# Attention over four head groups: key transfers of a new group spread over three steps, and the copy of the maxima's rows moved ahead of the last early maximum

### What is the reference?

```python
q, k, v = (hidden_states @ W.T for W in (Wq, Wk, Wv))     # shortened
q = q * cos + rotate_half(q) * sin
k = k * cos + rotate_half(k) * sin
...
mem_out = einsum(q_feat, memory) / denom                  # elu features, linear memory
scores = jnp.einsum('bhqd,bhkd->bhqk', q, k) * scale
attn = jnp.einsum('bhqk,bhkd->bhqd', jax.nn.softmax(scores, axis=-1), v)
g = jax.nn.sigmoid(gate)
combined = g * mem_out + (1.0 - g) * attn
return combined.transpose(0, 2, 1, 3).reshape(B, S, H) @ Wo.T
```

### Which lines change?

SyncE no longer issues the six key transfers of a new group together at the end of the last step of a group. It issues two in each of the three following steps, each behind a wait for a count of weighted values: the first of a pair when three, the second when seven rounds of the running step's values are done. On VectorE seven early maxima in place of eight stand between the tile of maxima and the copy of the rows; the eighth follows the copy. `EARLY` itself, and with it TensorE's order of instructions and its waits, stays.

```diff
--- before.py
+++ after.py
@@ -1265,9 +1265,9 @@
                     src = q_dram[part, g * HPG * HD:(g + 1) * HPG * HD, col:col + BLOCK].rearrange("(h r) n -> r h n", r=HD)
                     e.dma_start(QS[b][HD * i:HD * (i + 1)], src).then_inc(s_q[b], 16)
 
-            def load_keys(g):
-                for i, part in enumerate(K_PARTS):
-                    src = k_dram[part, g * HPG * HD:(g + 1) * HPG * HD, :].rearrange("(h r) n -> r h n", r=HD)
+            def load_keys(g, rows=range(6)):
+                for i in rows:
+                    src = k_dram[K_PARTS[i], g * HPG * HD:(g + 1) * HPG * HD, :].rearrange("(h r) n -> r h n", r=HD)
                     e.dma_start(KS[g % 2][HD * i:HD * (i + 1)], src).then_inc(s_k[g % 2], 16)
 
             def store_max(b, st):
@@ -1302,8 +1302,11 @@
                 if st + 3 < STEPS:
                     e.wait_ge(s["pv"], (st + 1) * 16)
                     load_queries(st + 3)
-                    if st % BLOCKS == BLOCKS - 1 and st // BLOCKS + 2 < HGROUPS:
-                        load_keys(st // BLOCKS + 2)
+                    g, third = (st + 1) // BLOCKS + 1, (st + 1) % BLOCKS
+                    if st + 1 >= BLOCKS and g < HGROUPS and third < 3:
+                        for i in range(2):
+                            e.wait_ge(s["pv"], (st + 1) * 16 + 3 + 4 * i)
+                            load_keys(g, range(2 * third + i, 2 * third + i + 1))
 
         def pe(e):
             ln_pe(e)
@@ -1650,11 +1653,11 @@
                 nc.vector.reciprocal(rden, rawT.rearrange("p (i n) -> p i n", n=VW)[:, :, HD]).then_inc(s["rden"], 1)
 
             def turn(m, r):
-                maxima(m, range(EARLY if r else 0, 64), r % 3)
+                maxima(m, range(EARLY - 1, 64), r % 3)
                 if r >= 2:
                     denominators(m - 2)
                 largest(m, r % 3)
-                maxima(m + 1, range(EARLY), (r + 1) % 3)
+                maxima(m + 1, range(EARLY - 1), (r + 1) % 3)
                 rows(m, r % 3)
 
 
@@ -1668,7 +1671,7 @@
             link(nc.vector.tensor_scalar(omg, gp, -1.0, 1.0, ALU.mult, ALU.add))
             maxima(0, range(4 * FEAT, 64), 0)
             largest(0, 0)
-            maxima(1, range(EARLY), 1)
+            maxima(1, range(EARLY - 1), 1)
             rows(0, 0)
 
             v.wait_ge(s["comb"], TILES)
@@ -1677,7 +1680,7 @@
                                     ALU.mult).then_inc(s["mden"], 1)
             for m in range(1, STEPS - 1):
                 turn(m, m)
-            maxima(STEPS - 1, range(EARLY, 64), (STEPS - 1) % 3)
+            maxima(STEPS - 1, range(EARLY - 1, 64), (STEPS - 1) % 3)
             denominators(STEPS - 3)
             largest(STEPS - 1, (STEPS - 1) % 3)
             rows(STEPS - 1, (STEPS - 1) % 3)
```

### What does the profiler show before the change?

How to read it: one execution, slowest core, us unless ns; L and a number is a source line. 1 busy time by engine, 2 the same in 40 slices (tenths; PEclk the granted TensorE clock), 3 DMA queues, 4 the chain that set the end, 5 groups by cost and what they waited for, 6 DMA issues and landing times.

```text
span 1378.8 us, 32205 instructions
## 1 busy us (share of the span) xinstructions
PE 1262.7 (92%) x13816; PEld 675.0 (49%) x13816; DVE 1037.0 (75%) x2202; ACT 704.1 (51%) x929; POOL 234.6 (17%) x289
## 2 busy tenths in 40 slices
PE   6899889899989588689999999999999999999977
PEld 5454677765448354273444444444344444444254
DVE  7465641864565669699999989999899999997074
ACT  3212012242220334646777777777677777777932
POOL 2421030115000439332000000000000000000012
PEclk9999999999999799699999999999999999999998
DMA  9699054034964004630000040000400000000011
GB/s 344 212 369 379 1 200 175 18 110 150 380 260 145 1 1 134 132 55 2 14 14 2 13 60 14 14 2 14 59 14 2 14 14 14 14 2 2 2 62 62
DMA packets 48783, 119.80 MB, mean 87 GB/s; under 512 B 12444, under 2 KB 41214, under 8 KB 44286
## 3 DMA queue, kind: packets, MB, share of 16 engines
q1 hardware_dynamic: 47108, 112.55, 24.8%
q0 software_dynamic: 1536, 5.24, 1.2%
HBM read 103.92 MB, written 13.65 MB: 85 GB/s over the span
## 4 chain that ended last, share of the span: by engine, by line
PE 80%; DVE 10%; issue 3%; ACT 3%; DMA 2%; POOL 1%; SPq 1%; DVEq 0%; ACTq 0%; POOLq 0%
PE psum L1371 16%; PE psum L1434 15%; PE psum L1410 15%; PE psum L456 6%; PE psum L571 5%; PE psum L472 3%; PE psum L516 3%; DVE area L1629 3%; PE psum L1043 2%; PE psum L538 2%; PE psum L861 2%; ACT area L1556 1%; PE psum L440 1%; PE psum L271 1%; PE psum L872 1%
## 5 line engine op out<-in xcount | busy, mean ns | idle before, releaser
L1629 DVE TENSOR_REDUCE area<-psum 128x1 f32<-128x512 f32 x1024 | 646.4, 686 | 55.4 <-PE psum L1371 43.7
L1556 ACT ACTIVATE area<-psum 128x1024 f32<-128x1024 f32 x512 | 497.2, 1022 | 178.5 <-PE psum L1410 177.5
L1371 PE MATMUL psum<-area 96*32 96x512 bf16 (+1 forms) x3856 | 379.2, 383 | 21.5 <-DVE area L1629 8.5
L1410 PE MATMUL psum<-area 99*32 99x512 bf16 x4096 | 321.4, 381 | 2.7 <-ACT area L1556 2.7
L1434 PE MATMUL psum<-area 128*32 128x512 f32 x2048 | 268.1, 594 | 1.3 <-issue 1.3
L1371 PEld LDWEIGHTS psum<-area 96*32 96x32 bf16 (+1 forms) x3856 | 118.8, 96 | 181.0 <-issue 64.7
L1410 PEld LDWEIGHTS psum<-area 99*32 99x32 bf16 x4096 | 118.3, 97 | 160.2 <-issue 71.0
L1752 POOL TENSOR_TENSOR area<-area 128x16 f32<-128x16 f32 x16 | 3.5, 217 | 605.3 <-DVE area L1650 605.3
L1434 PEld LDWEIGHTS psum<-area 128*32 128x32 f32 x2048 | 68.6, 111 | 56.4 <-issue 13.1
L257 ACT COPY xnT<-psum 128x512 f32<-128x512 f32 x48 | 27.8, 587 | 131.5 <-PE psum L271 131.0
L456 PE MATMUL psum<-xnT,area 128*128 128x512 f32 (+1 forms) x192 | 86.0, 597 | 0.4 <-ACT area L592 0.4
(11 more groups left out here) (221 smaller groups left out, 1375.9 us busy)
## 6 DMA issues: line engine op xcount, KB each, us to landing
area<-in_expert_rows SPq DMA_DIRECT2D x32, 2176.0 KB, 10.0
area<-q_parts SPq DMA_DIRECT2D x96, 64.0 KB, 2.3
area<-k_parts SPq DMA_DIRECT2D x24, 256.0 KB, 8.8
dispatch_table<-xn SPq DMA_DIRECT2D x2, 2048.0 KB, 9.3
area<-in_L_ffn_switch_w SPq DMA_DIRECT2D x16, 256.0 KB, 4.2
k_parts<-area SPq DMA_DIRECT2D x8, 384.0 KB, 3.3
q_parts<-area SPq DMA_DIRECT2D x6, 384.0 KB, 13.3
x_res<-in_L_attn_x SPq DMA_DIRECT2D x4, 512.0 KB, 5.8
```

The source lines that it names most:

```text
L1371: ins = nc.tensor.matmul(bank[5 + (b + j) % 3][r:r + width, :], QS[b][0:STACK, h, qt * P + r:qt * P + r + width], KS[keys % 2][0:STACK, h, ...
L1410: ins = nc.tensor.matmul(bank[h][r:r + VW, :], KS[g % 2][0:STACK_M, h, kt * P + r:kt * P + r + VW], QS[b][0:STACK_M, h, :], start=True, st ...
L1556: nc.scalar.activation(PT[kt % 4][:, 2 * pair:2 * pair + 2, :], psum[:, 2 * pair * 512:(2 * pair + 2) * 512].rearrange("p (h n) -> p h n", ...
L1629: nc.vector.tensor_reduce(mx[r][:, j // 4, j % 4:j % 4 + 1], bank[5 + (r + j) % 3], AX_X, ALU.max).then_inc(s["mxd"], 1)
```

### How long did it take before?

| | |
|---|---|
| time, median of 3 | 1379.08 us (1378.63 to 1380.44) |
| the profiled execution | 1380.57 us |
| its span | 1378.8 us |
| mean granted TensorE clock | 0.962 |
| TensorE matmuls busy | 1262.7 us (92%) |
| VectorE busy | 1037.0 us (75%) |
| ScalarE busy | 704.1 us (51%) |
| maxima on VectorE, L1629 | 1024 of 686 ns, 646.4 us; 55.4 us idle before them |
| keys, area<-k_parts | 24 of 256 KB, 8.8 us to landing |
| queries, area<-q_parts | 96 of 64 KB, 2.3 us to landing |
| chain that ended last | PE 80%, DVE 10%, issue 3%, ACT 3%, DMA 2% |

### What was predicted before the run?

TensorE was taken to bound the attention, busy 42.78 us of an ordinary 43 us step. Keys 5.8 us plus copy 5.3 us make 11.1 us off 1379.1, so 1368.0 us, range 1365.3 to 1372.0.

### Faster or slower?

The kernel now needs 0.86% less time.

| | before | after |
|---|---|---|
| median time | 1379.76 us (6 runs, 1378.15 to 1382.06) | 1368.31 us (6 runs, 1365.41 to 1371.53) |
| ratio | | 0.9914, 95% interval 0.9897 to 0.9932 |
| the profiled execution | 1380.57 us | 1371.53 us |
| its span | 1378.8 us | 1369.7 us |
| copy of the rows to copy, 14 intervals | 608.90 us | 596.96 us |

The account below looks back on a forecast made before the run.

Parts of the forecast that it names:

- The keys: Two long steps with six back-to-back key transfers: spreading them recovers 5.8 us of 6.5 us lost.
- the 0.7 us that I kept back: Two long steps: part of the 6.5 us lost that was counted as not recovered, leaving 5.8 us.
- 2 + 4.5 us: Time lost in the two long steps, 45 and 48 us, over 43 us each; 6.5 us in all.
- The reason itself: Two long steps: TensorE's instructions arrive late behind a burst of key bytes; transfers several microseconds apart should leave room.
- The copy: Once a step, VectorE copies the maxima ahead of the eighth early maximum: 0.38 us in 14 steps, 5.3 us.
- worst case: Strongest way to the other side, about 1382 us; its copy part: the copy waits for the transpose instead of hiding.
- The other side: Spread transfers each delay an instruction fetch, 12 us lost for 6.5, and the copy waits: about 1382 us; slower 0.03.

### Why was the prediction right?

The prediction was 1368.0 us with a range of 1365.3 to 1372.0; measured were 1368.3 us, 11.4 us under the kernel before (ratio 0.9914, 0.9897 to 0.9932).

The main cause is two separate gains, both in TensorE's time. With the key transfers spread and the copy left as it was, the kernel took 1373.2 us, and the 14 intervals of the attention, each from one copy of the maxima's rows to the next, were 6.6 us shorter in sum than before; with the copy moved and the keys left together it took 1373.4 us, and they were 5.3 us shorter. The whole change has 11.9 us there, the sum of the two.

**The keys.** The prediction read two long steps, 45 and 48 us among steps of 43, as TensorE waiting for late instructions behind a burst of key bytes, and put the spread transfers at 5.8 us. They gave 6.6 us. The term was sized too low by 0.8 us, mostly the 0.7 us that I kept back as not recovered without a row that spoke for it: nothing of the two long steps was left. What the prediction took as lost, 2 + 4.5 us, is also not what its windows of 45 and 48 us over 43 give, which is 2 + 5; by the intervals it is 1.9 and 4.7 us. The cause is shown. TensorE's instructions come in blocks of 16.4 KB every 8 to 9 us. Behind the six transfers, 1.5 MB at some 120 GB/s over 13 us, the next block moved 16 and 17 us after the one before, and TensorE then stood for 1.33 and 2.67 us with nothing to wait for but issue. In the runs where two blocks were 15 to 18 us apart there was always such a stall, of 0.4 to 3.8 us; up to 11 us apart none; and 11.5 us apart one of 3.28 us, when TensorE, with the keys sent twice, had just come out of a stall and had only the one block of 256 instructions to work on. The starts of all ten stalls lie whole multiples of 256 TensorE instructions apart. Each spread transfer takes 1.5 us, and no block was over 10 us behind another.

The reason itself was rough in one point. I took the burst as what hurts. The same burst issued 5 us later in the same step cost nothing in one step and 0.75 us in another, and issued later still it cost 6.3 us in one step and 1.1 us in the other: it hurts by where the next block falls due in it. Nor does a block have to wait for a burst's end. With the keys loaded twice, the second time into a room that nothing reads, the burst went on to 833 us, and the block moved at 821 us, 9 us late; that kernel was 9.0 us slower than the one before, not 20 to 28 as I had expected. The Trainium skill, page DMA: Bandwidth & Descriptors, section Queues, rings and completion order, has each DMA engine go round its queue rows by packets; that the block gets through at 821 us of a burst to 833 us agrees, but a turn of some 7 to 9 us is what the runs measured. What makes the turn so long, and why it was about 1 us once, stays open.

**The copy.** The prediction had the copy at 0.29 us behind the transpose and TensorE's next score matmul at 0.61 us behind it instead of 0.99. Measured are 0.27 and 0.61 us. It put this at 0.38 us in 14 steps, 5.3 us; an ordinary interval went from 43.10 to 42.70 us, 0.40 us. The last of the 14 intervals gave only 0.05 us (41.94 to 41.89), so the 5.3 us came as some 0.4 us in 13 intervals: a step fewer and a little more in each made up for one another. The copy does wait for the transpose now, 0.21 us each time, which the prediction named as part of its worst case. It costs nothing, because VectorE is not the bound: in a step of 42.70 us after the change TensorE is busy for 42.70 us, VectorE for 40.65.

**The other side.** The prediction's way to 1382 us was that each spread transfer delays a block, 12 us lost in place of 6.5, and that the copy waits for the transpose. Its terms do not give 1382: they make 1379.1 + 5.5 = 1384.6 us without any gain from the copy, and 1379.3 us with all of it. It did not come: the three steps with spread transfers took 42.73, 42.74 and 42.73 us, and 42.64, 42.73 and 42.63 us, as those without.

### What carries over to other kernels?

A step of a regular loop that is longer than its neighbours, with the engine idle on "issue", calls for a look at the instruction queue in the DMA view: here blocks that stood twice their usual distance apart, 16 and 17 us, were a price of bulk transfers that no data wait showed. Put gaps between bulk transfers rather than make them smaller in sum, and leave the queue that issues them free at the time when a small transfer on the path is due: six spaced transfers in one step cleared the instruction stall but made the next step wait 1.4 us for a row store behind them. Where an in-order engine waits for a short copy on another engine, put the copy ahead of the last independent piece of work there, even if the copy then has to wait a little itself.

### What was not expected of the hardware?

An instruction block of 16.4 KB came some 7 to 9 us late behind key packets that kept the DMA engines full. TensorE bridged part of that with what it had: in nine of ten stalls it ran dry 17.1 to 18.3 us after the packet of the block before the late one, which is two blocks' worth at its pace of 8.6 us; in the tenth, right after a restart, 8.4 us after that restart, one block's worth. From the start of the late block's packet to the first matmul another 3.1 to 3.7 us passed (819.5 to 822.7 us and 993.1 to 996.6 us before).

A stall of 2.67 us also lowered the granted clock, one of 1.33 us did not. Windows of the kernel before behind the first stall, about the second, and behind it:

```profile
820.00:824.00 4.00, 2.67 (x42) 0.90 (x38) 2.01 (x4) 1.42 (x2) 0.00 (x0) 1.00 0.00 0
...
993.00:997.00 4.00, 1.33 (x24) 0.46 (x17) 0.93 (x2) 1.10 (x2) 0.00 (x0) 0.96 0.09 9
...
997.00:1001.00 4.00, 4.00 (x44) 1.70 (x40) 2.33 (x4) 1.02 (x1) 0.00 (x0) 0.61 0.02 4
```

With a clock of 1.00 at 820 to 824 us and 0.61 at 997 to 1001 us, part of the last window was spent at 1.2 GHz, the lower of the two levels. Four us at 0.61 do the work of 2.4 at full clock, so by an estimate the clock cost 1.6 us, and with the stall of 2.67 us that is 4.3 of the 4.7 us by which the step was longer. One stall of 3.13 us, with the keys together and late, made its step 6.3 us longer in the same way (0.78 from 834 to 844 us). The length of the stall alone does not decide it: with the keys loaded twice, one of 3.52 us left the clock at 1.00 for the 8.5 us behind it (1001.6 to 1010.1 us).
